# Expert weights as one row per partition, fetched with 3 indirect DMAs per tile instead of 12

**Trace summary.** The page is one execution under the profiler, slowest core; times in us unless marked ns, Lnnn a source line. Parts: engine busy times, 40 slices in busy tenths (PEclk is TensorE's granted clock), DMA queues, the critical chain, the costliest instruction groups (busy, mean ns, idle before and its releaser), DMA issues.

```text
span 2949.8 us, 35964 instructions; the slowest of 8 cores (2812.7 to 2949.8 us)
## 1 busy us (share of the span) xinstructions
PE 2220.8 (75%) x11962; PEld 1037.2 (35%) x11962; DVE 1065.6 (36%) x1995; ACT 975.5 (33%) x1612; POOL 898.6 (30%) x933
## 2 busy tenths in 40 slices
PE   3778888888888884899589775766657665777776
PEld 1334434344343442344334332332323232333332
DVE  4576666767667664123253111111111111111111
ACT  3656576666666664000201111111111111111111
POOL 0111121211212111010022554545445453555552
PEclk9889999999999996899789887987878787888888
DMA  7799978788787877678676989396979797856827
GB/s 196 146 121 133 128 108 115 109 113 116 108 115 108 116 99 153 119 124 193 236 157 136 227 189 212 58 240 110 227 117 218 142 221 134 178 135 125 157 46 176
DMA packets 167746, 432.24 MB, mean 147 GB/s; under 512 B 69056, under 2 KB 85824, under 8 KB 152576
## 3 DMA queue, kind: packets, MB, share of 16 engines
q0 software_dynamic: 145280, 363.65, 71.6%
q1 hardware_dynamic: 22288, 66.30, 7.3%
HBM read 1016.36 MB, written 156.31 MB: 398 GB/s over the span
## 4 chain that ended last, share of the span: by engine, by line
PE 28%; another core or an unknown queue 12%; DMA 12%; issue 3%; DVE 3%; POOL 2%; ACT 0%; DVEq 0%; ACTq 0%; POOLq 0%; SPq 0%
PE pgu L1358 12%; PE pm L1051 7%; PE pd L1421 7%; DMA PG<-wex,g_rt 5%; DMA PD<-wex,idx 4%; DMA PG<-wc,g_wrb 2%; DMA xl_scr<-xn 1%; POOL PD L1276 1%; PE ptf L1383 1%; PE ph L1369 1%; DVE hm L1512 1%; DMA ynb<-yn_scr 1%; DVE hTm L1519 0%; POOL PG L1265 0%
## 5 line engine op out<-in xcount | busy, mean ns | idle before, releaser
L429 PE MATMUL pq<-xln,wt 128*128 128x512 bf16 x3184 | 732.9, 382 | 18.4 <-ACT sz L622 16.3
L1421 PE MATMUL pd<-PD,hTm 128*128 128x512 bf16 x1320 | 396.8, 460 | 259.2 <-DVE hTm L1519 104.2
L1358 PE MATMUL pgu<-PG,xTm 128*128 128x512 bf16 x2256 | 549.4, 393 | 39.8 <-DMA PG<-wex,g_rt 36.9
L429 PEld LDWEIGHTS pq<-xln,wt 128*128 128x128 bf16 x3184 | 302.7, 99 | 378.4 <-issue 53.4
L1519 DVE COPY hTm<-ph 128x256 bf16<-128x256 bf16 x165 | 48.0, 291 | 833.4 <-PE ph L1369 405.8
L1358 PEld LDWEIGHTS pgu<-PG,xTm 128*128 128x128 bf16 x2256 | 220.5, 101 | 288.3 <-issue 85.1
L381 POOL TENSOR_TENSOR accq<-accq,g 128x1024 f32<-128x1024 f32 x32 | 75.1, 2346 | 808.2 <-ACT g L686 808.2
L1276 POOL DMA_INDIRECT PD<-wex,idx x282 | 281.1, 997 | 85.9 <-issue 79.2
L1421 PEld LDWEIGHTS pd<-PD,hTm 128*128 128x128 bf16 x1320 | 140.7, 112 | 457.3 <-issue 374.5
L808 DVE SCALAR_TENSOR_TENSOR acc<-raw,cw,acc 128x1024 f32<-128x1024 bf16 x192 | 246.5, 1284 | 122.3 <-ACT acc L638 108.5
L1478 ACT ACTIVATE xTm<-ptf 128x512 bf16<-128x512 bf16 x188 | 112.0, 596 | 351.4 <-remote 174.5
(11 more groups left out here) (220 smaller groups left out, 2464.2 us busy)
## 6 DMA issues: line engine op xcount, KB each, us to landing
wc<-wex POOLq DMA_DIRECT2D x128, 512.0 KB, 22.9
wt<-w1p POOLq DMA_DIRECT2D x66, 512.0 KB, 19.8
xf<-xin SPq DMA_DIRECT2D x16, 1024.0 KB, 5.6
wc<-wsx POOLq DMA_DIRECT2D x18, 512.0 KB, 48.9
yn_scr<-gw SPq DMA_DIRECT2D x32, 256.0 KB, 2.3
ynb<-yn_scr SPq DMA_DIRECT2D x4, 2048.0 KB, 23.1
g_xln2f<-w2t POOLq DMA_DIRECT2D x8, 1024.0 KB, 25.9
xres<-xin SPq DMA_DIRECT2D x32, 256.0 KB, 5.5
```

What stands on the lines that cost most here:

```text
L429: mm = tensor.matmul(pq[q % 2][0:m, 0:b - a], w[:, kc, 0:m], xln[:, kc, a:b], start=(kc == 0), stop=(kc == KC - 1))
L1358: mm = tensor.matmul(pgu[(3 * i + j) % 2][:, :], src[:, kc, :], PG[P][:, j, 512 * kc:512 * kc + 512], start=(kc == 0), stop=(kc == KC - 1))
L1421: mm = tensor.matmul(pd[db // 2][:, (db % 2) * 512:(db % 2) * 512 + 512], hT[i % 2][:, kc, :], PD[P][:, kc, db * 512:db * 512 + 512], star ...
```

**Old kernel.**

| what | value |
|---|---|
| time, median of 3 runs | 2974.02 us (2958.74 to 2983.83) |
| profiled execution, its own time | 2952.46 us |
| its span on the slowest core (core 4) | 2949.8 us |
| spans of all cores | 2812.7 to 2949.8 us |
| granted TensorE clock, mean of core 4 | 0.897 |
| busy share of the span: PE, DVE, ACT, POOL | 75%, 36%, 33%, 30% |
| software DMA queue (q0) | 145280 packets, 363.65 MB, 71.6% of 16 engines |
| PE busy from 1480 to 2950 us (the expert tiles) | 1046.46 of 1470 us |
| DMA packets from 1480 to 2950 us | 97019, of which 59696 under 512 B |

**Task.**

```python
scores = sigmoid(x @ router_w.T)                      # x [T, 2048], 16 experts
_, topk_idx = top_k(scores + e_bias[None, :], 4)
topk_w = take_along_axis(scores, topk_idx, axis=1)
topk_w = topk_w / (topk_w.sum(axis=-1, keepdims=True) + 1e-20)
combine = zeros((T, 16)).at[arange(T)[:, None], topk_idx].add(topk_w)
def step(acc, xs):
    gu_w, d_w, c = xs                                 # [1536, 2048], [2048, 768]
    g, u = split(x @ gu_w.T, 2, axis=1)
    return (acc + c[:, None] * (silu(g) * u @ d_w.T), None)
routed, _ = scan(step, zeros_like(x), (gate_up_proj, down_proj, combine.T))
shared = silu(x @ shared_gate_w.T) * (x @ shared_up_w.T) @ shared_down_w.T
return routed + shared
```

**Modification.** The f32 weights of an expert come from the host with one long row per SBUF partition: wga holds the two banks that are cast ahead (64 KB a row), wgb the third bank (32 KB a row) and wdn the down projection (48 KB a row). The two scratch tensors of cast banks become one (32 KB a row). A tile then takes 3 indirect DMAs of 128 rows: banks 0 and 1 in one, issued when bank 1 of the tile two before is released; bank 2; and the down projection. The cast in the mixer keeps its 128 transfers, each now with strided rows on both sides. Two index tables and three VectorE instructions go.

```diff
@@ -90,9 +90,8 @@
         gpsimd.dma_start(out=wc[3][:, 2048 * c:2048 * c + 2048],
                          in_=din["wsx"][128 * c:128 * c + 128, :]).then_inc(hand["s_ps"], 16)
         return
-    dst, col = (wc[c // 4], c % 4) if c < 8 else (wc[2], c - 12)
-    gpsimd.dma_start(out=dst[128 * e:128 * e + 128, 2048 * col:2048 * col + 2048],
-                     in_=din["wex"][(18 * e + c) * 128:(18 * e + c + 1) * 128, :]
+    gpsimd.dma_start(out=wc[0][128 * e:128 * e + 128, 2048 * c:2048 * c + 2048],
+                     in_=din["wga"][128 * e:128 * e + 128, 2048 * c:2048 * c + 2048]
                      ).then_inc(hand["s_pc"], 16)
 
 
@@ -1132,8 +1131,6 @@
         return t
     wrbi = hand["wrb"][:, :, :].rearrange("p k e -> p (k e)").bitcast(I32)
     idxG = wrbi[:, 0:47]
-    idx2 = crt[:, 128:316].bitcast(I32).rearrange("p (t q) -> p t q", q=4)
-    idx3 = small("idx3", [128, 47, 6], I32, 1152)
     idxt = wrbi[:, 48:96]
     idxs = crt[:, 316:364].bitcast(I32)
     idxS = small("idxS", [128, 8], I32, 32)
@@ -1247,7 +1244,6 @@
 
             def pool(gpsimd):
                 r_wc = gpsimd.to_reg(NE * 128 - 1)
-                r_wex = gpsimd.to_reg(NE * 18 * 128 - 1)
                 r_tok = gpsimd.to_reg(TOK - 1)
                 r_out = gpsimd.to_reg(TOK + 127)
 
@@ -1255,28 +1251,22 @@
                     t, P = tile_of(i - 8), place(i)
                     if i >= 9:
                         gpsimd.wait_ge(s_gu, 3 * (i - 2) + j + 1)
-                    if j < 2:
-                        gpsimd.indirect_dma_start(
-                            out=PG[P][:, j, :], out_offset=None, in_=wc[j][:, :],
-                            in_offset=bass.IndirectOffsetOnAxis(ap=idxG[:, t:t + 1], axis=0),
-                            bounds_check=r_wc, oob_is_err=False).then_inc(d_G[P][j], 16)
-                    else:
-                        for q in range(4):
-                            gpsimd.indirect_dma_start(
-                                out=PG[P][:, j, 2048 * q:2048 * q + 2048], out_offset=None,
-                                in_=din["wex"][:, :],
-                                in_offset=bass.IndirectOffsetOnAxis(ap=idx2[:, t, q:q + 1], axis=0),
-                                bounds_check=r_wex, oob_is_err=False).then_inc(d_G[P][j], 16)
+                    dst, src = ((PG[P][:, 0:2, :].rearrange("p j o -> p (j o)"), wc[0]) if j == 1 else
+                                (PG[P][:, 2, :], din["wgb"]))
+                    gpsimd.indirect_dma_start(
+                        out=dst, out_offset=None, in_=src[:, :],
+                        in_offset=bass.IndirectOffsetOnAxis(ap=idxG[:, t:t + 1], axis=0),
+                        bounds_check=r_wc, oob_is_err=False).then_inc(d_G[P][j], 16)
 
                 def load_down(i):
                     t, P = tile_of(i - 8), place(i)
                     if i >= 9:
                         gpsimd.wait_ge(s_dn, 4 * (i - 1))
-                    for kc in range(6):
-                        gpsimd.indirect_dma_start(
-                            out=PD[P][:, kc, :], out_offset=None, in_=din["wex"][:, :],
-                            in_offset=bass.IndirectOffsetOnAxis(ap=idx3[:, t, kc:kc + 1], axis=0),
-                            bounds_check=r_wex, oob_is_err=False).then_inc(d_D[P], 16)
+                    gpsimd.indirect_dma_start(
+                        out=PD[P][:, :, :].rearrange("p k o -> p (k o)"), out_offset=None,
+                        in_=din["wdn"][:, :],
+                        in_offset=bass.IndirectOffsetOnAxis(ap=idxG[:, t:t + 1], axis=0),
+                        bounds_check=r_wc, oob_is_err=False).then_inc(d_D[P], 16)
 
                 def gather(s):
                     if s >= 3:
@@ -1304,7 +1294,7 @@
                 scatter(0)
                 gpsimd.wait_ge(s_idw, 1)
                 gpsimd.wait_ge(hand["s_pc"], 16 * hand["n_pc"])
-                for j in range(3):
+                for j in (1, 2):
                     load_bank(8, j)
                 load_down(8)
                 for i in range(1, 4):
@@ -1344,10 +1334,8 @@
                         n = nload[i]
                         if i < 8:
                             tensor.wait_ge(hand["d_GS"][j], 16)
-                        elif j < 2:
-                            tensor.wait_ge(d_G[P][j], 16 * n)
-                        else:
-                            tensor.wait_ge(d_G[P][j], 64 * n)
+                        elif j != 1:
+                            tensor.wait_ge(d_G[P][max(j, 1)], 16 * n)
                     if i < 8:
                         src = xlT[:, i, :, :]
                     else:
@@ -1409,7 +1397,7 @@
                             if i < 8:
                                 tensor.wait_ge(hand["d_GS"][3], 16)
                             else:
-                                tensor.wait_ge(d_D[P], 96 * nload[i])
+                                tensor.wait_ge(d_D[P], 16 * nload[i])
                             if i == 0:
                                 tensor.wait_ge(s_sig, 1)
                             else:
@@ -1611,19 +1599,9 @@
                     vector.wait_ge(s_v.h, m)
                     m = s_v.up(vector.scalar_tensor_tensor(
                         t16[:, 0:47, 0], tef[:, 0:47], 128.0, same[:, :], op0=ALU.mult, op1=ALU.add))
-                    m = s_v.up(vector.scalar_tensor_tensor(
-                        t16[:, 0:47, 1], tef[:, 0:47], float(18 * 128), same[:, :],
-                        op0=ALU.mult, op1=ALU.add))
-                    vector.wait_ge(s_v.h, m)
-                    m = s_v.up(vector.tensor_scalar(idxG[:, :], t16[:, 0:47, 0], chrow[:, 0:1], None,
-                                                    op0=ALU.add))
-                    vector.wait_ge(s_v.h, m)
-                    vector.tensor_tensor(
-                        idx3[:, :, :], t16[:, 0:47, 1].unsqueeze(2).to_broadcast([128, 47, 6]),
-                        _bc(chrow[:, 12:18], 1, 47), op=ALU.add)
-                    vector.tensor_tensor(
-                        idx2[:, :, :], t16[:, 0:47, 1].unsqueeze(2).to_broadcast([128, 47, 4]),
-                        _bc(chrow[:, 8:12], 1, 47), op=ALU.add).then_inc(s_idw, 1)
+                    vector.wait_ge(s_v.h, m)
+                    vector.tensor_scalar(idxG[:, :], t16[:, 0:47, 0], chrow[:, 0:1], None,
+                                         op0=ALU.add).then_inc(s_idw, 1)
 
                     m = s_v.up(vector.scalar_tensor_tensor(
                         pos[:, :, :], _bc(cex[:, :], 1, 8), 128.0, prk[:, :, :],
@@ -1742,7 +1720,8 @@
         ("convw", [128, NCC * 4]), ("convb", [128, NCC]),
         ("dtb", [NH, 1]), ("alog", [NH, 1]), ("dpp", [128, 32]),
         ("normw", [128, 32]), ("w2t", [DIN, D]), ("wrt", [D, NE]),
-        ("ebias", [1, NE]), ("wex", [NE * 18 * 128, D]), ("wsx", [18 * 128, D]),
+        ("ebias", [1, NE]), ("wga", [NE * 128, 16384]),
+        ("wgb", [NE * 128, 8192]), ("wdn", [NE * 128, 12288]), ("wsx", [18 * 128, D]),
     ]:
         din[name] = nc.dram_tensor(name, shp, F32, kind="ExternalInput").ap()
 
@@ -1752,8 +1731,7 @@
         return nc.dram_tensor(name, shape, dt, kind="Internal").ap()
     yn_scr = scratch("yn_scr", [DIN, TOK], BF16)
     xl_scr = scratch("xl_scr", [TOK, XW], F32)
-    wc = [scratch("wc0", [NE * 128, 8192], BF16), scratch("wc1", [NE * 128, 8192], BF16),
-          None, scratch("wc3", [128, 36864], BF16)]
+    wc = [scratch("wc0", [NE * 128, 16384], BF16), None, None, scratch("wc3", [128, 36864], BF16)]
     scr = {"yn": yn_scr, "cdr": scratch("cdr_scr", [NH, 8], F32)}
 
     ones_w = nc.inline_tensor(np.ones((128, 128), dtype=bf16), "ones_w").ap()
@@ -1830,10 +1808,10 @@
     sh["ebias"] = C(A(L0_ffn_e_bias).reshape(1, NE))
     gu = A(L0_ffn_gate_up_proj).reshape(NE, 2, 3, 256, 4, 4, 128)
     dn = A(L0_ffn_down_proj).transpose(0, 2, 1).reshape(NE, 6, 128, D)
-    wex = np.empty((NE, 18, 128, D), np.float32)
-    wex[:, 0:12] = gu.transpose(0, 2, 4, 6, 5, 1, 3).reshape(NE, 12, 128, D)
-    wex[:, 12:18] = dn
-    sh["wex"] = wex.reshape(NE * 18 * 128, D)
+    wg = gu.transpose(0, 2, 4, 6, 5, 1, 3).reshape(NE, 12, 128, D).transpose(0, 2, 1, 3)
+    sh["wga"] = C(wg[:, :, 0:8]).reshape(NE * 128, 16384)
+    sh["wgb"] = C(wg[:, :, 8:12]).reshape(NE * 128, 8192)
+    sh["wdn"] = C(dn.transpose(0, 2, 1, 3)).reshape(NE * 128, 12288)
     sg = np.stack([A(L0_ffn_shared_gate_w), A(L0_ffn_shared_up_w)]).reshape(2, 3, 256, 4, 4, 128)
     wsx = np.empty((18, 128, D), np.float32)
     wsx[0:12] = sg.transpose(1, 3, 5, 4, 0, 2).reshape(12, 128, D)
```

**Forecast.** The prediction took the expert tiles from about 1480 us on as the bound, with waits on new weights and a hold by GpSimd's issues. 228 us won less some 45 left about 184 of 2974: 2790 us, range 2670 to 2915.

**Outcome.** The kernel now needs 4.3% less time.

The changed kernel takes 2841.22 us (median; 2838.91 to 2850.31) against 2978.93 us of the kernel before on the same chip. The ratio is 0.9565 with a 95% interval of 0.9508 to 0.9622: 4.35% faster. One of the four executions of the kernel before was a slow one (3071.26 us); the ratio leaves it out, and the median of the other three is 2974.02 us.

A forecast was written before the change was run, and what follows sets the result against it.

The forecast's parts named there:

- the hold comes from the run of issues: Expert tiles: GpSimd's run of some twelve indirect DMA issues causes the unexplained waits; nine go, 11.6 us less a tile.
- the small steps of the other engines: Expert tiles: what the run of issues was taken to hold, as in VectorE's late copy, a 7.62 us TensorE wait.
- another core or an unknown queue: Profile's label for what ends waits in the expert tiles, 12% of the span, about 354 us; read as GpSimd's own work.
- The won time: Expert tiles bringing no new weights, about 30 of 47: 7.6 us won in each, 228 us in all.
- The time given back to the transfers: Tiles loading new weights: shorter tiles hide less of the transfer, so a fifth of the gain, some 45 us, is lost.
- One core for all: Expert tiles: the hold and its 228 us were counted with no distinction between cores.
- GpSimd's own time: Expert tiles: nine issues less shorten GpSimd's run by 11.6 us a tile; the sum has no separate term for it.
- The other side: Expert loads: hold not from issues, long rows under 200 GB/s, 10 us more on 17 loads, 3140 us; slower: chance 0.07.
- The later request for bank 0: Banks 0 and 1 wait for bank 1's release, some 4 us later on perhaps ten exposed loads, covered by nine fewer issues.

**Why the prediction was right, and which term was off.**

The prediction was 2790 us, range 2670 to 2915, faster with a chance of 0.86; measured were 2841 us, a gain of 133 us on the 2974 us of before where 184 were forecast. The main cause of the gain: the kernel before had GpSimd issue 12 indirect DMAs per expert tile (and a gather and a scatter) almost without a gap, and on cores 4 to 7, which set the time, such a run held back TensorE's signals (its semaphore updates) to the other engines, in one tile by 1.5 us at first and 8.9 us at its end. On core 4, 181 of 640 came late, and none of ScalarE's or VectorE's. Tiles with no weights to wait for took 25.0 us instead of 16.8 there. With 3 issues no core shows such a wait. In the profiled executions this hold is worth, as an estimate, 67 of the 110 us gained: without it the slowest core would have been core 1, with 2882.8 us in place of core 4's 2949.8. The other 43 us are core 1's own, which held nothing and went to 2840.0 us.

- **That the hold comes from the run of issues, not from the transfer of weights: right, but two readings were loose.** The prediction let the run hold "the small steps of the other engines"; those were late only where they waited for a signal of TensorE, and ScalarE's and VectorE's own signals never were. It also took the whole 12% of "another core or an unknown queue", 354 us, for the hold, of which 5 points stand on core 1 too, where nothing is held. With the nine issues replaced by 12.4 us of plain GpSimd arithmetic per tile the tiles stayed at 16.8 us. With all weight transfers but the first left out the long tiles stayed at 25.8 us, until the issues were cut to 3 (2847.67 against 2446.67 us; 16.8 us a tile). With the long rows alone and 12 issues the ratio was 1.0019 (0.997 to 1.0068).
- **The won time, 30 tiles at 7.6 us = 228 us: nearly right.** On core 4, 31 tiles won 256 us, 8.3 us each. The 7.6 us were one wait of one tile; the granted clock came back as well, in three such tiles from between 0.86 and 0.89 to 1.00, and TensorE's own busy time in them fell from 18.6-20.2 to 16.4-17.0 us.
- **The time given back to the transfers, "a fifth, some 45 us": this is the term that failed.** It was 141 of 256 us, more than half. The weights of 16 tiles still have to come, the DMA engines' time on core 4 stayed at about 1140 us, and a load that was hidden behind two tiles of 26 us is not hidden behind two of 17: such a tile grew from 26 to 40 us. TensorE's waits for weights on core 4 rose from 116 us (76 + 37 + 3) to 357 us (297 + 37 + 23). The sum could have been made from the trace of before: the loads under way at 1740 us kept the DMA share at 1.0 for another 100 us. Against 28 us more won than forecast stand 96 us more given back, so the two misses cancelled in part, and it is partly luck that the forecast came as near as 51 us.
- **One core for all: a step that was missing.** The rows came from the slowest core, 4, and the prediction took the hold as common. Cores 0 to 3 of that chip had none: 16.7 to 16.8 us tiles with 12 issues. They gained only 38 us (median of the die, 2847.0 to 2809.1), and core 1 now sets the end. Even a perfect cure on cores 4 to 7 would have ended at core 1's 2883 us in that profile. The kernel with arithmetic in place of the nine issues shows it: no hold, and 2881 us, ratio 0.9762.
- **GpSimd's own time: at nothing in the sum, and worth 1.3 to 2 points of the 4.35%.** The arithmetic in place of the issues gave a ratio of 0.9762 (2881 us) and the whole change 0.9565 (2841 us). Requests behind 11 us of other work came later; tiles waiting for weights on core 1 took 729 us in sum before, 721 with the arithmetic and 684 after. The Trainium skill, page "Perfetto Trace Analysis", section "DMA Optimizations", takes an engine that looks busy with slices, as opposed to actual DMA time, as the sign that descriptor generation is the bottleneck. The trace agrees where no weights move: GpSimd, busy for 13.3 of the 16.8 us of a tile on core 1 before, then set the tile, 18.6 us on core 0 against 16.8 with 3 issues. The page suggests balancing the DMAs over several engines, which no run here tried.
- **The other side, long rows moving slower than 200 GB/s: did not come.** Tiles that waited for weights ran at 207 and 179 GB/s after, and at 171 GB/s before. Nor did long rows help: with them alone, fetched in the pieces of before, the ratio was 1.0019. The Trainium skill, page "DMA: Bandwidth & Descriptors", section "Bandwidth", has as its rule to batch DMAs to 1 MiB or more. By it the pieces of before, 128 rows of 8 KB or more and so at least 1 MiB of source, were large enough, and the trace agrees: with 4 to 6 MiB in each the DMA engines' time went from 1139 to 1136 us on core 4 and from 1185 to 1152 us on core 1.
- **The later request for bank 0: no visible cost, as forecast.** With the banks apart the ratio was 0.9593 (0.9503 to 0.9683), not to be told from the change's.

What stays open: why TensorE's signals, and no other engine's, are held by a run of issues, and why on four of eight cores, cores 4 to 7 on the chip of the profiles and, by the spans of the kernel before, cores 0 to 3 on another. Nor did a run part the issuing on GpSimd from the packets that each issue sends: the 423 issues that went took 144 packets each with them (145280 to 84368), skipped rows or not. The trace shows when signals arrive, not where they wait.

**What to carry to other kernels.**

An indirect DMA costs its issuing engine 1.26 to 1.29 us even when every row is out of bounds and nothing moves, so count issues per tile against the tile's length, and make a row of the table hold all that one index fetches. Before adding up gains per tile, look at all cores for the wait in question, and ask which transfer was hidden by the time that is about to vanish: here over half of it came back as exposed transfer. What is left now is in the main the transfer of weights: on core 1 the DMA engines are busy for 1152 of the 1360 us of the expert tiles.

**What the runs showed of the hardware.**

- A run of about 13 indirect issues back to back delayed TensorE's semaphore signals by up to 9 us in the tile shown, on four of the eight cores (170 to 189 of 608 to 640 signals on cores 4 to 7; ScalarE's and VectorE's never). Elementwise work of the same length on GpSimd does so hardly or not at all (0 to 27 us of waits in sum). With 7 issues, on another chip, two of the four cores that are long there kept a smaller hold (121 and 297 us of waits in sum, against 701 to 999 us with 12 on cores 4 to 7 of the first).
- Which half of the chip is held seems to differ by chip: the kernel before was long on cores 4 to 7 (2949.8 us on core 4, 2882.8 on core 1) on one and on cores 0 to 3 (2954 us on core 0, 2861 on core 4) on another. The second is read from spans, without a trace.
- The issue time does not depend on the size of the transfer: 0.99 to 1.04 us for rows of 8, 32 or 48 KB. The Trainium skill, page "DMA: Bandwidth & Descriptors", section "Anatomy of one DMA — SWDGE (gpsimd) path", has descriptor generation as a small part and says many descriptors can be emitted before the cost shows. In this trace an issue takes 1 us per indirect DMA of 128 rows, and at 12 per tile it showed: 18.6 us tiles on core 0 with no weights to move, against 16.8 us with 3.
- 41,328 packets under 512 B fewer (59,696 before, 18,368 after, core 1, from 1480 us on) took 24 us off the DMA engines' time, which was 1185 us: their own share of it fell from 36 to 12 us.
